# Weight stream of a recommender kernel: each transfer fetches its rows as a left and a right half

## The chip, the cores and the metric

The kernel runs on one Trainium2 chip, on all 8 of its cores (cores 0 to 3 are one die, 4 to 7 the other). Each core takes 128 of the 1024 samples and works alone; nothing is exchanged between cores. The metric is the device time of the slowest core, in microseconds (us).

A core has five engines with their own instruction streams: TensorE (PE; PEld is its weight load), VectorE (DVE), ScalarE (ACT), GpSimd (POOL) and SyncE (SP). Sixteen DMA engines per core move data between DRAM (HBM) and the on-chip memory SBUF, which has 128 partitions.

## The reference

Each sample becomes a vector `x0` of D = 41 * 64 = 2624 numbers: two looked-up rows, 13 numeric features times a row each, 26 looked-up category rows. Then come four cross layers with full 2624 x 2624 weights, a dense tower of four layers, and one logit:

```python
x = x0
for i in range(4):
    x = x0 * (x @ Wc[i] + bc[i]) + x
h = relu(x0 @ W0 + b0)                      # 2624 -> 1024
for i in range(3):
    h = relu(h @ Wh[i] + bh[i])             # 1024 -> 1024
y = sigmoid(concat([x, h]) @ Wf + bf)
```

Everything is float32. The weights are about 134 MB, and every core reads all of them.

## The kernel before, in words

The weights are cut on the host into 112 tiles (the list `TILES`), in the order in which the core uses them, and laid one behind the other in DRAM as one flat array, `stream`. A tile is 128 rows of weights (one per partition) by up to 2626 columns, or several narrower slabs of 128 rows side by side. It is stored row by row as the partitions want it: partition 0's columns, then partition 1's, and so on. 114 transfers bring the 112 tiles, as two late tiles (the 1024-column ones) come in two transfers each. Sixty transfers have 2624 columns (1312 KB), 29 have 2048 (1024 KB), six 2626, four 2560, the rest fewer. All widths are even.

- **SP** (line 341) issues every weight transfer, in the order of `TILES`, into a ring `raw` of 7 slots of 2640 columns. Before it issues tile i it waits until PE is through with tile i - 7 (`s_pe`). The few other transfers of SP stand between them: the small inputs (line 314), the biases written to DRAM in two parts (line 319) and read back as rows (lines 325, 330 and 337), and the result at the end.
- **ACT** (line 449) waits for the transfer and rounds the tile to a "head" `w_hi` (4 slots).
- **DVE** (line 563) subtracts the head from the raw tile, which leaves the rest `w_lo` in the place of the raw tile.
- **PE** (line 642) multiplies: per 128-row slab and column chunk, head times head, head times rest of the activations, rest times head, all added up in PSUM. The chunks are 438 or 512 columns wide.
- **POOL** gathers the 28 embedding rows per sample at the start, through a DMA queue of its own.

Transfers, slots and waits are plain counts in the program; no scheduler moves anything. The phases in order are: the numeric part of cross layer 0 and of the dense layer, the rest of both, cross layers 1 and 2 with the dense tower between, and cross layer 3 in transposed form (phases N3 and L3) with the logit at the end. The last transfers, from L3, are narrow: four of 1024 columns, two of 1408, one of 1356 and one of 452.

Of the kernel before, what the change touches and what calls it, by code (L numbers as in the profile page):

```python
# [5 lines left out]
P = 128  # L6
# [134 lines left out]
PIECES_BEFORE, PE_BEFORE, AT_STREAM = [0], [0], [0]  # L141
# [77 lines left out]
def pe_after(i):  # L219
    return PE_BEFORE[i + 1]  # L220
# [8 lines left out]
def build(nc, stream, table, small_in, fold, out):  # L229
# [5 lines left out]
    with ExitStack() as ctx:  # L235
        def sb(name, shape, dt=f32):
            return ctx.enter_context(nc.sbuf_tensor(name, shape, dt))
# [4 lines left out]
        raw = sb("raw", [P, RAW, SLOT])  # L242
# [3 lines left out]
        h = sb("h", [P, MLP])  # L246
# [52 lines left out]
        def slot(buf, i, a, b, where=slice(0, P)):  # L299
            return buf[where, i % buf.shape[1], a:b]  # L300

        def loaded(i, col):

            ph, t = TILES[i]
            if i in IN_LOADS:
                return s_load[(i, [n for n, (a, b) in enumerate(ph.transfers(t)) if a <= col < b][0])], 16
            return s_raw[i % RAW], 16 * len([j for j in range(i % RAW, i + 1, RAW) if j not in IN_LOADS])
# [4 lines left out]
        @block.sync  # L312
        def _(sp):
            sp.dma_start(small[:], small_in).then_inc(s_small, 16)
            for i, (ph, t) in enumerate(TILES):
                if i == SP_BIAS_OUT:
                    sp.wait_ge(s_bias_split, 2)
                    for part_no, b in enumerate((bias_hi, bias_lo)):
                        sp.dma_start(bias_dram[part_no].rearrange("(p c) -> p c", c=P),
                                     b[0:N_BIAS_ROWS].bitcast(f32)).then_inc(s_bias_out, 16)  # L320
                if i == SP_FW_BIAS:
                    sp.wait_ge(s_bias_out, 32)
                    for name, fw, n in (("M", fw_dense, MLP), ("L0", fw_cross, D)):
                        r0 = BIAS_ROW0[name] * P
                        sp.dma_start(fw[FW_ROWS:P, 0:n].bitcast(f32), bias_dram[:, r0:r0 + n]).then_inc(s_fw_bias, 16)
                if i == SP_ROWS:
                    for name, p0, n, w in (("L1", L1_AT, N_CROSS, XB), ("L2", L2_AT, N_CROSS, XB), ("H", H_AT, N_HB, BANK)):
                        r0 = BIAS_ROW0[name] * P
                        for part_no in range(2):
                            sp.dma_start(rows[p0 + part_no * n:p0 + (part_no + 1) * n, 0:w].bitcast(f32),  # L330
                                         bias_dram[part_no, r0:r0 + n * w].rearrange("(c k) -> c k", k=w)
                                         ).then_inc(s_rows, 16)
                if i >= RAW:
                    sp.wait_ge(s_pe, pe_after(i - RAW))
                if i == SP_L3_BIAS:
                    r0 = BIAS_ROW0["L3"] * P
                    sp.dma_start(fw_cross[FW_ROWS:P, 0:L3_COLS].bitcast(f32), bias_dram[:, r0:r0 + L3_COLS]
                                 ).then_inc(s_l3_bias, 16)
                for a, b in ph.transfers(t):
                    src = stream[AT_STREAM[i] + P * a:AT_STREAM[i] + P * b].rearrange("(p c) -> p c", p=P)  # L340
                    sp.dma_start(slot(raw, i, a, b), src).then_inc(loaded(i, a)[0], 16)
            sp.wait_ge(s_res, 1)
            sp.dma_start(out.rearrange("p c -> c p"), res[:]).then_inc(s_stored, 16)
            sp.wait_ge(s_stored, 16)
# [227 lines left out]
        def _(pe):  # L572
# [55 lines left out]
            def slabs_of(ph, t):  # L628
                return [(pos, j * ph.width(t) - ph.at[ph.spans[t][0]]) for j, (_, pos) in enumerate(ph.tiles[t])]
# [15 lines left out]
            def piece_with(i, c, off):  # L645
                ph, t = TILES[i]
                a = off + ph.at[c] - (ph.at[ph.n_chunks // 2] if in_second_half(ph, t, c) else 0)
                return PIECES_BEFORE[i] + 1 + [n for n, (_, b) in enumerate(ph.pieces(t)) if a < b][0]
# [272 lines left out]
```

## Time and profile before

| | us |
|---|---|
| median of 3 runs | 419.89 |
| lowest, highest | 419.18, 448.54 |
| profiled execution, span of the slowest core (core 3) | 418.4 |
| spans of the 8 cores | 413.1 to 418.4 |
| busy PE, DVE, ACT, POOL on core 3 | 383.2, 330.6, 273.7, 50.5 |

The profiled execution's own time on the host's clock is not listed beside it; its span is 1.5 us under the median of the runs, and these 1.5 us are taken as what lies around the span.

How to read the page: busy time is the sum of an engine's instructions; a matmul's end is modelled, so a busy PE is not PE at its peak. The 40 slices give busy shares in tenths. The DMA share is the mean busy share of the 16 DMA engines, where "busy" is the time that the packets took, waiting for data included. A packet is what one DMA engine moves for one descriptor; here a weight packet is one partition's row of a transfer. The chain of waits follows the work that ended last back to the start, through whatever released each step.

### The profile page before, as it was taken

To read this page: it belongs to the slowest core of one execution; us is meant where nothing else is said; L and a number is where in the kernel's file an instruction comes from. 1 tells how busy PE (TensorE), PEld (TensorE's weight loads), DVE (VectorE), ACT (ScalarE), POOL (GpSimd) and SP (SyncE) were. 2 spreads that over 40 slices of the span, in tenths; PEclk is the share of its full clock that TensorE was granted. 3 is DMA by queue.
4 is the path that set the end of the run, shared out by engine and by line. 5 is a ranking of instruction groups with operands and counts; after the bars stand their busy time and mean duration, and the time that the engine had idled before them with its cause. 6 is when DMAs were issued, how large, how long until landed. Compare 5 with 4: busy or idle time off the path is not lost.

```text
span 418.4 us, 4549 instructions; the slowest of 8 cores (413.1 to 418.4 us)
## 1 busy us (share of the span) xinstructions
PE 383.2 (92%) x1806; PEld 320.8 (77%) x1806; DVE 330.6 (79%) x241; ACT 273.7 (65%) x227; POOL 50.5 (12%) x37
## 2 busy tenths in 40 slices
PE   0887689999999999999998999999999998899997
PEld 0565377978878998998886998988986766688776
DVE  1568767778687986878988797788869888899795
ACT  3566457565565875768866675866858776766673
POOL 3888820000000000001110000200000000000000
PEclk9989679999999999999999999999999999999999
DMA  7999999999999999999999999999999999999980
GB/s 228 326 322 310 263 344 344 338 345 340 338 348 345 344 333 334 344 342 336 336 341 348 346 334 339 336 338 348 320 320 345 339 352 332 339 339 348 322 289 16
DMA packets 17855, 135.46 MB, mean 324 GB/s; under 512 B 2357, under 2 KB 2758, under 8 KB 5158
## 3 DMA queue, kind: packets, MB, share of 16 engines
q1 hardware_dynamic: 16910, 134.19, 94.9%
q0 software_dynamic: 896, 0.92, 1.4%
q8 instruction: 15, 0.25, 0.2%
q10 hardware_dynamic: 28, 0.05, 0.0%
q14 instruction: 6, 0.05, 0.0%
HBM read 135.03 MB, written 0.13 MB: 323 GB/s over the span
## 4 chain that ended last, share of the span: by engine, by line
PE 45%; DMA 38%; DVE 9%; ACT 6%; issue 1%; SPq 0%; ACTq 0%; DVEq 0%
PE ps L642 43%; DMA raw<-stream 38%; DVE w_lo L563 7%; ACT w_hi L449 6%; PE ps L593 1%; DVE x L491 1%; PE ps L600 1%; DVE xT_hi L480 1%; ACT wfh L396 0%; PE ps L764 0%; ACT f_blocks L380 0%; PE ps L697 0%; PE ps L614 0%; ACT x0T_hi L402 0%; DVE x L508 0%
## 5 line engine op out<-in xcount | busy, mean ns | idle before, releaser
L563 DVE TENSOR_TENSOR w_lo<-raw,w_hi 128x2624 fp32r<-128x2624 f32 (+9 forms) x150 | 291.0, 1973 | 75.8 <-ACT w_hi L449 75.6
L449 ACT CAST w_hi<-raw 128x2624 fp32r<-128x2624 f32 (+9 forms) x150 | 242.3, 1645 | 102.1 <-DMA raw<-stream 98.4
L642 PE MATMUL ps<-w_hi,xT_hi 128*128 128x438 f32 (+3 forms) x252 | 59.3, 369 | 1.7 <-ACT w_hi L449 1.7
L642 PE MATMUL ps<-w_lo,xT_hi 128*128 128x438 f32 (+3 forms) x252 | 58.3, 364 | 1.0 <-DVE w_lo L563 0.9
L642 PE MATMUL ps<-w_hi,x0T_hi 128*128 128x512 f32 (+4 forms) x194 | 57.7, 375 | 1.0 <-ACT w_hi L449 0.9
L642 PE MATMUL ps<-w_hi,xT_lo 128*128 128x438 f32 (+3 forms) x252 | 57.4, 361 | 0.0
L642 PE MATMUL ps<-w_hi,x0T_lo 128*128 128x512 f32 (+4 forms) x194 | 56.3, 367 | 0.0
L642 PE MATMUL ps<-w_lo,x0T_hi 128*128 128x512 f32 (+4 forms) x194 | 51.2, 376 | 2.9 <-DVE w_lo L563 2.8
L642 PEld LDWEIGHTS ps<-w_lo,xT_hi 128*128 128x128 f32 (+1 forms) x252 | 45.8, 188 | 5.8 <-DVE w_lo L563 3.2
L642 PEld LDWEIGHTS ps<-w_hi,xT_hi 128*128 128x128 f32 (+1 forms) x252 | 45.0, 189 | 6.5 <-issue 4.0
L642 PEld LDWEIGHTS ps<-w_hi,xT_lo 128*128 128x128 f32 (+1 forms) x252 | 46.4, 188 | 2.7
L642 PE MATMUL ps<-w_hi,f_blocks 128*128 128x512 f32 (+6 forms) x98 | 28.7, 431 | 16.2 <-ACT w_hi L449 14.7
L351 POOL DMA_INDIRECT x<-table,idx_ok x28 | 41.9, 1497 | 13.1 <-issue 7.3
L642 PEld LDWEIGHTS ps<-w_lo,x0T_hi 128*128 128x128 f32 x194 | 34.2, 189 | 11.3 <-DVE w_lo L563 7.7
L642 PEld LDWEIGHTS ps<-w_hi,x0T_hi 128*128 128x128 f32 x194 | 36.3, 191 | 8.1 <-issue 3.4
L642 PEld LDWEIGHTS ps<-w_hi,x0T_lo 128*128 128x128 f32 x194 | 36.1, 189 | 4.5
L642 PE MATMUL ps<-w_lo,f_blocks 128*128 128x512 f32 (+6 forms) x98 | 29.2, 435 | 9.2 <-DVE w_lo L563 9.0
L642 PEld LDWEIGHTS ps<-w_hi,f_blocks 128*128 128x128 f32 (+1 forms) x98 | 18.2, 216 | 23.2 <-issue 20.9
L642 PEld LDWEIGHTS ps<-w_lo,f_blocks 128*128 128x128 f32 (+1 forms) x98 | 18.2, 217 | 17.1 <-DVE w_lo L563 15.4
L365 POOL TENSOR_TENSOR wfh<-x0T_hi,x0T_lo 128x512 f32<-128x512 f32 (+1 forms) x4 | 5.9, 1476 | 150.8 <-ACT h L425 111.3
L642 PE MATMUL ps<-w_hi,hT_hi 128*128 128x512 f32 x48 | 19.7, 410 | 0.0
L402 ACT CAST xT_hi<-ps 128x512 fp32r<-128x512 f32 (+1 forms) x12 | 6.4, 534 | 19.8 <-PE ps L593 19.8
(73 smaller groups left out, 182.6 us busy)
## 6 DMA issues: line engine op xcount, KB each, us to landing
raw<-stream SPq DMA_DIRECT2D x60, 1312.0 KB, 17.9
raw<-stream SPq DMA_DIRECT2D x29, 1024.0 KB, 16.4
raw<-stream SPq DMA_DIRECT2D x6, 1313.0 KB, 18.7
raw<-stream SPq DMA_DIRECT2D x4, 1280.0 KB
raw<-stream SPq DMA_DIRECT2D x4, 512.0 KB, 15.2
raw<-stream SPq DMA_DIRECT2D x3, 656.0 KB
raw<-stream SPq DMA_DIRECT2D x2, 867.0 KB, 12.8
raw<-stream SPq DMA_DIRECT2D x2, 704.0 KB
```

Source lines behind the costliest of these rows:

```text
L351: nc.gpsimd.indirect_dma_start(out=x0[:, at:at + EMB], out_offset=None, in_=table, in_offset=bass.IndirectOffsetOnAxis(ap=idx_ok[:, j:j + ...
L365: nc.gpsimd.tensor_tensor(y_tmp[:, 0:(b - a) * P], heads, rests, ALU.add).then_inc(s_y_sum, 1)
L402: nc.scalar.copy(st_hi[stationary(kind)][:, a:b, :].rearrange("p t c -> p (t c)"), z).then_inc(s_head[kind], 1)
L449: nc.scalar.copy(slot(w_hi, i, a, b), slot(raw, i, a, b)).then_inc(s_hi, 1)
L480: nc.vector.tensor_tensor(kept[block2], z[block2], kept[block2], ALU.subtract).then_inc(s_fw, 1)
L491: nc.vector.scalar_tensor_tensor(x[:, a:b], z, 1.0, x0[:, a:b], ALU.add, ALU.mult).then_inc(s_x, 1)
L563: nc.vector.tensor_tensor(slot(w_lo, i, a, b), slot(raw, i, a, b), slot(w_hi, i, a, b), ALU.subtract).then_inc(s_lo, 1)
L593: mm = nc.tensor.transpose(ps[:, TURN_BANK, j * P:(j + 1) * P], src[:, col:col + P], ident)
L600: return nc.tensor.matmul(ps[:, ph.bank0 + c, 0:w], sel[k, mark, :], rows[k, 0:w], start=start, stop=False, skip_group_check=not start)
L642: return nc.tensor.matmul(ps[:, ph.bank0 + c, 0:n], st[where, pos, :], moving[where, a:a + n], start=start, stop=stop, skip_group_check=ph ...
```

## The change: two half-width blocks per transfer

On the host, each transfer's block of `stream` is split into its left and right columns, and the two halves are stored one after the other, each row by row. A transfer's access pattern then has three levels instead of two: partition, half, column. Source and destination are both read that way, so the row that a partition receives is the same, in the same place in the slot. Each transfer still moves the same bytes with one instruction and one semaphore; the pieces of a row are half as long (5248 bytes instead of 10496 for the 2624-column tiles).

```diff
@@ SP's stream
                 for a, b in ph.transfers(t):
-                    src = stream[AT_STREAM[i] + P * a:AT_STREAM[i] + P * b].rearrange("(p c) -> p c", p=P)
-                    sp.dma_start(slot(raw, i, a, b), src).then_inc(loaded(i, a)[0], 16)
+                    src = stream[AT_STREAM[i] + P * a:AT_STREAM[i] + P * b].rearrange("(h p c) -> p h c", h=2, p=P)
+                    sp.dma_start(slot(raw, i, a, b).rearrange("p (h c) -> p h c", h=2), src).then_inc(loaded(i, a)[0], 16)
@@ the host's layout
-        blocks += [tile[:, a:b].reshape(-1) for a, b in ph.transfers(t)]
+        blocks += [half.reshape(-1) for a, b in ph.transfers(t) for half in np.split(tile[:, a:b], 2, axis=1)]
```

Instructions and their order are the same on PE, DVE, ACT and POOL. On SP only the shapes of the weight transfers differ; the first rows of its stream, before (-) and after (+):

```order
-L341 DMA raw<-stream 128x2624 x5
-L341 DMA raw<-stream 128x1312
+L341 DMA raw<-stream 128x2x1312 x5
+L341 DMA raw<-stream 128x2x656
```

No transfer changed its place among the others; each has 256 pieces in place of 128.

## Rows read from the trace of the kernel before

**Rows 1.** The page: span, busy times, and DMA share and rate in 40 slices.
```profile
span 418.4 us, 4549 instructions; the slowest of 8 cores (413.1 to 418.4 us)
...
PE 383.2 (92%) x1806; PEld 320.8 (77%) x1806; DVE 330.6 (79%) x241; ACT 273.7 (65%) x227; POOL 50.5 (12%) x37
...
DMA  7999999999999999999999999999999999999980
GB/s 228 326 322 310 263 344 344 338 345 340 338 348 345 344 333 334 344 342 336 336 341 348 346 334 339 336 338 348 320 320 345 339 352 332 339 339 348 322 289 16
```
**Rows 2.** The page, DMA queues: packets, MB, share of 16 engines.
```profile
DMA packets 17855, 135.46 MB, mean 324 GB/s; under 512 B 2357, under 2 KB 2758, under 8 KB 5158
...
q1 hardware_dynamic: 16910, 134.19, 94.9%
```
**Rows 3.** DMA view: issues, count, KB each, median us from issue to landing.
```profile
raw<-stream SPq DMA_DIRECT2D x60, 1312.0 KB, 17.9
raw<-stream SPq DMA_DIRECT2D x29, 1024.0 KB, 16.4
...
raw<-stream SPq DMA_DIRECT2D x1, 226.0 KB, 10.7
```
**Rows 4.** The tile `raw` on SP: instructions, ns (least/median/most) of one.
```profile
L341 SPq DMA_DIRECT2D raw<-stream x114: 327/328/8481, 1.2 to 399.9; - x114
```
**Rows 5.** SP's own waits: us in total, times, longest.
```profile
SPq L341 <- PE ps L642: 346.7, 102, 12.6
```
**Rows 6.** Waits of the engines, the same columns.
```profile
ACT w_hi L449 <- DMA raw<-stream: 98.4, 76, 4.4
```
**Rows 7.** The page: the chain that ended last, by engine.
```profile
PE 45%; DMA 38%; DVE 9%; ACT 6%; issue 1%; SPq 0%; ACTq 0%; DVEq 0%
```
**Rows 8.** Stretches of core 3: length, busy (count), PEclk, DMA share, GB/s.
```profile
48.00:51.00 3.00, 2.06 (x6) 0.81 (x4) 2.97 (x6) 1.33 (x1) 2.19 (x4) 0.50 1.01 158
70.00:90.00 20.00, 19.60 (x96) 17.13 (x96) 15.47 (x7) 12.66 (x7) 0.00 (x0) 1.00 1.00 341
323.00:345.00 22.00, 20.64 (x91) 15.12 (x91) 18.98 (x18) 16.87 (x20) 0.00 (x0) 1.00 0.99 343
376.00:390.00 14.00, 14.00 (x68) 11.31 (x67) 11.90 (x13) 9.50 (x11) 0.00 (x0) 1.00 1.00 350
391.00:397.00 6.00, 6.00 (x27) 4.56 (x26) 4.58 (x5) 3.93 (x5) 0.00 (x0) 1.00 0.99 316
```
**Rows 9.** The stretch 391 to 397 on cores 0 and 5, of eight.
```profile
core 0: us, PE busy (x) PEld busy (x) DVE busy (x) ACT busy (x) POOL busy (x), PEclk, DMA share, GB/s
391.00:397.00 6.00, 6.00 (x26) 4.39 (x25) 5.33 (x7) 4.68 (x5) 0.00 (x0) 1.00 1.01 348
...
core 5: us, PE busy (x) PEld busy (x) DVE busy (x) ACT busy (x) POOL busy (x), PEclk, DMA share, GB/s
391.00:397.00 6.00, 6.00 (x26) 4.61 (x26) 4.94 (x7) 4.27 (x5) 0.00 (x0) 1.00 0.99 301
```
**Rows 10.** DMA view, core 6, 402.9 to 403.4: packets, and the queue's share.
```profile
DMA packets 41, 0.20 MB, mean 406 GB/s; under 512 B 4, under 2 KB 4, under 8 KB 41
...
q1 hardware_dynamic: 41, 0.20, 97.5%
```
**Rows 11.** DMA view, core 3, 409.4 to 411, the same columns.
```profile
DMA packets 16, 0.02 MB, mean 15 GB/s; under 512 B 3, under 2 KB 16, under 8 KB 16
...
q1 hardware_dynamic: 16, 0.02, 3.9%
```
**Rows 12.** SP in order of time: start us, us taken, instruction.
```profile
1.18 3.67 SPq L341 DMA_DIRECT2D raw<-stream  x7
...
36.30 8.48 SPq L341 DMA_DIRECT2D raw<-stream  x1
```
**Rows 13.** The chain's last pieces in order of time: start us, us, what.
```profile
385.63 15.27 PE ps L642 x64
...
400.90 13.07 PE ps L642 x68
```
**Rows 14.** Waits of the engines between 365 and 418 us.
```profile
ACT w_hi L449 <- DMA raw<-stream: 13.7, 14, 1.8
```

## The prediction
> **What bounds the kernel now.** I read the page's slices first. The DMA share stands at 9 in nearly every slice, and from the sixth slice on the rate stays between 320 and 352 GB/s almost to the end [rows 1]. PE is busy 92% of the span [rows 1], so two resources are near their limit, and the reader should ask which of them the other waits for.
>
> The queue answers. Over the whole span the packets of SP's queue fill 94.9% of the sixteen engines' time [rows 2]; in single stretches the share is 0.99 to 1.00 [rows 8]. A 1312 KB transfer lands 17.9 us after its issue [rows 3]. At 341 GB/s [rows 8] its 1.343 MB take 3.94 us, so about 4.5 transfers are queued or moving at any time. SP waits 346.7 us for PE to free a slot [rows 5], but it never lets the queue run dry. ACT waits 98.4 us for transfers to land [rows 6]. So the stream of bytes sets the pace, and PE is close behind: the chain lies on PE for 45% and on DMA for 38% of the span [rows 7].
>
> The change touches neither bytes nor instructions of the engines; what matters is the time that a DMA engine takes for two short packets in place of one long one.
>
> **How many packets more.** There are 114 weight transfers [rows 4] of 128 rows each, so 14592 packets become 29184, and the queue's 16910 packets [rows 2] should become 31502. Spread over 16 engines that is 912 more per engine.
>
> **The price of one more packet.** No stretch of this trace has the new packet lengths throughout, so I bound it.
>
> *Undisturbed packets.* In half a microsecond near the end of core 6, 41 packets move 0.20 MB at 406 GB/s and fill 97.5% of the engines' time [rows 10]; this is well above the usual rate, so these packets hardly wait for data. They take 0.975 * 16 * 500 = 7800 ns together. At the very end of core 3, 16 packets fill 3.9% of 1.6 us [rows 11], 998 ns; three are tiny (under 512 B), the other 13 are rows of the last transfer, 226 KB / 128 = 1808 bytes. Let a packet cost f plus g per byte. Then 16 f + 23504 g = 998 and 41 f + 200000 g = 7800, which gives f = 7.3 ns and g = 0.0375 ns per byte. The rounding of 0.20 MB leaves f between 5 and 9 ns. With this price the change costs 912 * 7.3 = 6.7 us per engine, if nothing hides it.
>
> *The lower end.* In 70 to 90 us, with mostly 10496-byte rows, the rate is 341 GB/s; in 323 to 345 and 376 to 390, where the transfers are the 1024 KB ones with 8192-byte rows, it is 343 and 350 [rows 8]. Shorter rows are not slower there, so the price can be zero or a little below.
>
> *The upper end.* In 391 to 397 most packets are rows of the 512 KB pieces, 4096 bytes. Between the eight cores the rate lies from 348 down to 301 GB/s, with the engines full [rows 9]; core 3 has 316 [rows 8]. The middle, 325, makes a 4096-byte packet 16 * 4096 / 325 = 202 ns and an 8192-byte packet at 346.5 (the mean of 343 and 350) 378 ns: two short ones cost 25 ns more than a long one, 912 * 25 = 22.8 us. The best core gives -2 ns, so this stretch is noisy, but it points upwards.
>
> I take 7.3 ns, because it is measured on packets themselves and lies between the ends. Part of it is hidden. In 70 to 90 us a 10496-byte packet takes 16 * 10496 / 341 = 492 ns, and undisturbed it would take 7.3 + 0.0375 * 10496 = 401 ns. So an engine waits for data 18% of the time, and a fixed price that falls into such a wait costs nothing. I count 0.82 * 6.7 = 5.5 us (bounds 0 and 22.8).
>
> A rule speaks against this change as well: by the Trainium skill, DMA: Bandwidth & Descriptors, section "Why small descriptors are slow (HBM only)", the engine's internal bus pays about 3 cycles for each packet; at the 850 MHz that the page's Specifications give, that is an estimate of 3.5 ns, or 3.2 us for 912 packets, and the sum would come to about 421. The direction agrees with the undisturbed packets [rows 10, 11]; their 7.3 ns is twice the size, and I go by the measured one.
>
> **What the end gives back.** Bytes that arrive late delay the end only as far as PE has no work in store. From 385.63 us PE works through 15.27 and 13.07 us of products nearly without a break [rows 13], while ACT waits 13.7 us for transfers between 365 and 418, never longer than 1.8 us at a time [rows 14]. So ACT is just in time and PE has a small store, about one wait of ACT. I take 2 us off (bounds 0 and 4, a little over ACT's longest wait of the whole run, 4.4 [rows 6]).
>
> **What costs nothing.** SP's issue of a transfer takes 328 ns [rows 4]. If twice the pieces doubled it, SP would lose 114 * 0.33 = 38 us of a wait of 346.7 [rows 5]; each transfer would be queued 0.33 us later behind 4.5 others, and the 17.9 us queue covers that. Without the cover it would be 38 us. The first seven issues take 3.67 us [rows 12]; doubled, the first transfer would still be moving. Behind the biases, one issue took 8.48 us [rows 12]: the queue was full there, and with twice the descriptors SP may be held longer. What stands behind it are only further weight transfers and the bias rows, and a full queue means that the engines have work. If some of the engines should run dry, the nearest row is the dip to 158 GB/s in 48 to 51 us [rows 8], worth 3 * (1 - 158/341) = 1.6 us; I put zero and keep up to 2 us for the range. Landing times are counted from issue to the last byte, and the number of transfers, waits and slots is the same.
>
> **The sum.** The profiled span is 418.4 us; the median of the runs, 419.9, is 1.5 above it. 418.4 + 1.5 + 5.5 - 2 = 423.4, so 423: +0.8%, below what a measurement of this kernel can tell from no change with certainty (I use 2%, from 411.5 to 428.3).
>
> **The rivals.**
>
> 1. *Nothing moves (419 to 421).* The engines wait because all the cores together draw what the memory gives, and then the price falls into those waits entirely. For it: the rate is nearly the same for 10496 and 8192 bytes [rows 8], and hardly moves in 35 slices [rows 1]. Against it: 301 to 325 GB/s on short rows [rows 9]. The same time results if the hardware joins the halves again, so that the packet count stays at 16910; the two blocks lie apart in DRAM, which speaks against that. Chance 0.20.
> 2. *Slower: short packets stream worse than their undisturbed price (429 to 441).* The place is every weight transfer. The mechanism is that a stall for data is paid per packet and not per byte; its price is up to the 25 ns of 391 to 397, which gives 419.9 + 22.8 - 2 = 440.7. Half of it, 12.5 ns, gives 419.9 + 11.4 - 2 = 429.3. It decides from (8.4 + 2) / 0.912 = 11.4 ns on. For it: the engines are full in that stretch and still slow [rows 9]. Against it: the spread between cores, and that transfers are shorter there too. Chance 0.23.
> 3. *Faster (408 to 416).* The 350 GB/s in 376 to 390 is 2.6% above the 341 of the long rows [rows 8]. If another halving gave as much again over the whole stream of some 408 us, that would be 10.6 us, 409; if only the 38% of the span on which the chain lies on DMA [rows 7] gains, 159 * 0.026 = 4.1 us, 416. PE, busy 14.00 of 14 us in the same stretch, speaks for the smaller gain. Chance 0.07, of which 0.05 below 411.5. In its section "iDMA fabric — 4 AXI ports for 8 engines, asymmetric across TPBs" the same page of the Trainium skill, DMA: Bandwidth & Descriptors, reports about 702 GB/s for two cores that read one memory stack together in rows of 4 KiB; that would be 351 per core. The trace has 301 to 348 on such rows [rows 9] and does not bear it out.
>
> **How the numbers follow.** My forecast, that the price is paid in part (421 to 428.3), has 0.50, rival 1 has 0.20, rival 2 has 0.23, rival 3 has 0.07. Slower by over 2% is rival 2: 0.23. Faster by over 2% is the larger share of rival 3: 0.05. The rest is 0.72. The range reaches from 417, which leaves out most of rival 3, to 433, which takes in the lower half of rival 2.
>
> **What would show it.** Each step has its line in the page of the changed kernel: about 31500 packets on SP's queue; the DMA share still near 1.00 in 70 to 90 us with a rate of about 337 GB/s (5.5 us of some 408); ACT's wait for transfers up by 3 to 6 us from 98.4; PE's, DVE's and ACT's busy times as before. SP's issues may be longer, without any gap in the DMA slices. I am wrong if the rate in the middle is the same or higher, if it is below 330, if new gaps in the DMA share appear where SP is held, or if the packet count has not moved.

## The result and the profile after

The changed kernel takes 428.86 us (median of 4 runs, 427.66 to 430.1) against 419.53 us for the kernel before in the same set: a ratio of 1.0227, 95% interval 1.0203 to 1.0251, so slower by 9.3 us. Times here are medians of all runs, and ratios leave out the few that fell into a slower state of the chip, like the 448.54 us of one run of the kernel before. The prediction said 423, within what can be told from no change. The time lies in its range of 417 to 433, but the kernel is slower beyond the interval, which the prediction had given a chance of 0.23. The profiled execution's span rose from 418.4 to 428.3 us.

The page of the changed kernel on its slowest core, 7; these lines answer to [rows 1, 2, 7]:

```profile
span 428.3 us, 4549 instructions; the slowest of 8 cores (421.7 to 428.3 us)
...
PE 386.9 (90%) x1806; PEld 324.0 (76%) x1806; DVE 331.3 (77%) x241; ACT 274.0 (64%) x227; POOL 50.3 (12%) x37
...
GB/s 220 316 287 290 304 323 334 325 326 339 333 335 339 322 339 338 325 337 337 320 349 328 329 338 332 332 339 322 339 326 336 331 329 326 333 340 324 320 281 8
DMA packets 32447, 135.46 MB, mean 316 GB/s; under 512 B 2357, under 2 KB 3142, under 8 KB 32422
...
q1 hardware_dynamic: 31502, 134.19, 94.7%
...
PE 42%; DMA 39%; DVE 9%; ACT 7%; issue 1%; SPq 1%; ACTq 0%; DVEq 0%
```

The queue has 31502 packets for the same 134.19 MB, which is the count that the prediction worked out: 912 more per engine. They fill 94.7% of a span that is 9.9 us longer, so the engines are as full as before and for longer. PE, DVE and ACT are busy for nearly as long as before, so they do no extra work. The slices spread from 320 to 349 where they were 320 to 352, but there are more low ones.

Next, the issues (KB each, median us to landing), SP's issuing row (ns least/median/most of one, first and last start), ACT's wait over the whole span and, in the last line, from 365 us on (total us, times, longest):

```profile
raw<-stream SPq DMA_DIRECT2D x60, 1312.0 KB, 19.3
```

```profile
L341 SPq DMA_DIRECT2D raw<-stream x114: 367/368/8502, 1.2 to 409.2; - x114
```

```profile
ACT w_hi L449 <- DMA raw<-stream: 102.5, 80, 4.5
```

```profile
ACT w_hi L449 <- DMA raw<-stream: 18.7, 18, 2.7
```

A large transfer lands 1.4 us later than the 17.9 of [rows 3]. SP's issue of twice the pieces takes 368 ns in place of 328 [rows 4]. The last transfer is issued at 409.2 us, where it was 399.9 [rows 4]: 9.3 us late, and the end of the span comes 9.9 us late. ACT's wait grew by 4.1 us in all [rows 6]; from 365 us on it grew by 5.0, from 13.7 [rows 14], so before that it did not grow. The chain's last two entries (start, us, what) show the same thing. Before, PE was at the end of its chain from 385.63 us on [rows 13]; now a transfer stands in it until 408 us:

```profile
389.24 19.12 DMA raw<-stream
410.79 13.07 PE ps L642 x68
```

Single stretches on core 7, with the columns of [rows 8] (the last two are DMA share and GB/s):

```profile
70.00:90.00 20.00, 19.03 (x94) 16.55 (x93) 14.33 (x7) 12.15 (x8) 0.00 (x0) 1.00 0.99 324
323.00:345.00 22.00, 19.71 (x99) 14.92 (x98) 18.76 (x18) 15.86 (x17) 0.00 (x0) 1.00 0.99 332
376.00:390.00 14.00, 13.21 (x65) 10.57 (x63) 11.84 (x14) 8.31 (x10) 0.00 (x0) 1.00 0.99 331
391.00:397.00 6.00, 6.00 (x31) 4.62 (x30) 6.00 (x7) 4.98 (x6) 0.00 (x0) 1.00 1.00 326
```

The first is below the 330 at which the prediction called itself wrong, but these rows scatter by 8 GB/s, and those before by 34, so no price of a packet should be read from them. The stretch from 70 to 390 us is long enough. Its queue row (packets, MB, share of 16 engines), first of the kernel before, core 3, then of the changed one, core 7:

```profile
q1 hardware_dynamic: 12824, 108.50, 99.7%
```

```profile
q1 hardware_dynamic: 23485, 106.14, 99.4%
```

Sixteen engines have 5120 us there. Before, a megabyte took 0.997 * 5120 / 108.50 = 47.05 us of packet time at 118.2 packets; now it takes 0.994 * 5120 / 106.14 = 47.95 us at 221.3. That is 0.90 us for 103.1 packets, or 8.7 ns for each further one. Over 912 packets this makes 7.9 of the 9.3 us. The other 1.4 us are the time between packets: if one counts whole engine time instead of packet time (5120 / 108.50 and 5120 / 106.14), a further packet costs 10.2 ns, and 912 * 10.2 = 9.3 us. Each core shows it: over 70 to 390 us the eight lie at 338 to 341 GB/s before and at 332 to 334 after. The two queue rows are of the slowest core of each run; the means of all eight give a little less, 8.5 ns by packet time and 9.5 by engine time, or 7.8 and 8.7 us.

### The profile page after: what moved, and what is told of

Same layout as the page of the kernel before. It is cut to its first block, busy times and chain, and to the rows that moved or that the text cites. A ratio compares the mean times of both kernels' runs of the same rounds, so it can differ in the third digit from the quotient of the medians.

```text
span 428.3 us, 4549 instructions; the slowest of 8 cores (421.7 to 428.3 us)
## 1 busy us (share of the span) xinstructions
PE 386.9 (90%) x1806; PEld 324.0 (76%) x1806; DVE 331.3 (77%) x241; ACT 274.0 (64%) x227; POOL 50.3 (12%) x37
## 3 DMA queue, kind: packets, MB, share of 16 engines
q1 hardware_dynamic: 31502, 134.19, 94.7%
## 4 chain that ended last, share of the span: by engine, by line
PE 42%; DMA 39%; DVE 9%; ACT 7%; issue 1%; SPq 1%; ACTq 0%; DVEq 0%
PE ps L642 40%; DMA raw<-stream 39%; DVE w_lo L563 7%; ACT w_hi L449 6%; PE ps L593 1%; DVE xT_hi L480 1%; SPq L341 1%; DVE x L491 1%; PE ps L600 1%; ACT xT_hi L387 0%; PE ps L764 0%; ACT f_blocks L380 0%; DVE x0T_lo L473 0%; DVE hT_lo L473 0%; PE ps L614 0%
## 5 line engine op out<-in xcount | busy, mean ns | idle before, releaser
L642 PE MATMUL ps<-w_hi,xT_hi 128*128 128x438 f32 (+3 forms) x252 | 61.4, 379 | 3.1 <-ACT w_hi L449 2.9
L642 PE MATMUL ps<-w_hi,xT_lo 128*128 128x438 f32 (+3 forms) x252 | 58.6, 366 | 0.0
L642 PEld LDWEIGHTS ps<-w_hi,xT_hi 128*128 128x128 f32 (+1 forms) x252 | 46.3, 194 | 8.5 <-issue 5.8
L642 PEld LDWEIGHTS ps<-w_hi,xT_lo 128*128 128x128 f32 (+1 forms) x252 | 47.6, 193 | 2.9
L642 PEld LDWEIGHTS ps<-w_lo,x0T_hi 128*128 128x128 f32 x194 | 34.2, 188 | 11.2 <-DVE w_lo L563 7.4
L642 PEld LDWEIGHTS ps<-w_hi,f_blocks 128*128 128x128 f32 (+1 forms) x98 | 18.3, 216 | 26.3 <-issue 24.1
## 6 DMA issues: line engine op xcount, KB each, us to landing
raw<-stream SPq DMA_DIRECT2D x60, 1312.0 KB, 19.3
```

What stands on the lines that cost most here:

```text
L642: return nc.tensor.matmul(ps[:, ph.bank0 + c, 0:n], st[where, pos, :], moving[where, a:a + n], start=start, stop=stop, skip_group_check=ph ...
```

## The experiments

The theory after the result: every further packet costs a DMA engine about 10 ns (8.4 in the first expectations), wherever it lies, and the full queue passes that on to the end without any discount. The rivals: the two halves lie far apart in DRAM, and the jump costs; the halves start at addresses that are not multiples of 256 bytes; SP's longer issues leave the engines short of work; the loss arises only in the start or only in the network's mix of engines; and the prediction's own steps, that part of the price hides in waits for data and that the end gives some back.

The first four kernels ran on a chip on which PE was granted a lower clock (means of 0.84 to 0.93 of full speed) and the kernel before took 441.31 us; only their times are in this table, and the same four, run on another chip, are what is read below. On the first chip the same edits cost less (4.2 us for adjacent halves, 9.6 for quarters); no run shows why. The ratios are to the kernel before on the same chip.

| kernel | packets more per engine | us | before | ratio [95%] | ns per packet |
|---|---|---|---|---|---|
| the change | 912 | 428.86 | 419.53 | 1.0227 [1.0203, 1.0251] | 10.4 [9.3, 11.5] |
| halves adjacent | 912 | 428.03 | 418.09 | 1.0240 [1.0211, 1.0268] | 11.0 [9.7, 12.3] |
| halves padded to 256 B | 912 | 428.48 | 418.28 | 1.0248 [1.0224, 1.0272] | 11.4 [10.3, 12.5] |
| quarters | 2608 | 442.9 | 418.09 | 1.0629 [1.0572, 1.0686] | 10.1 [9.2, 11.0] |
| halves from tile 20 on | 752 | 425.19 | 418.09 | 1.0172 [1.0143, 1.0201] | 9.6 [8.0, 11.2] |
| halves up to tile 19 | 160 | 420.24 | 418.09 | 1.0052 [1.0029, 1.0074] | 13.6 [7.6, 19.3] |
| whole rows far apart | 0 | 418.48 | 418.28 | 1.0008 [0.9991, 1.0025] | |
| two tiles per transfer | -189 | 422.98 | 418.28 | 1.0116 [1.0091, 1.0142] | |
| the same with 22 pairs, ring of 8 | -198 | 425.73 | 423.34 | 1.0050 [1.0027, 1.0073] | |
| ring of 8 alone | 0 | 424.02 | 423.34 | 1.0013 [0.9979, 1.0048] | |
| first chip: halves adjacent | 912 | 445.51 | 441.31 | | |
| first chip: quarters | 2608 | 450.89 | 441.31 | | |
| first chip: whole rows apart | 0 | 442.33 | 441.31 | | |
| first chip: padded halves | 912 | 446.38 | 441.31 | | |

The price per packet is the ratio less 1, times the time before, over the packets.

**Where the halves lie.** In the first kernel the two halves of a row stand side by side in DRAM, with a gap of 64 numbers so that they stay two packets. In the second the rows of a run of tiles are interleaved, so that each row of a transfer is whole but lies a run's width from the next:

```diff
-src = stream[AT_STREAM[i] + P * a:AT_STREAM[i] + P * b].rearrange("(p c) -> p c", p=P)
+src = stream[at:at + P * (b - a + 2 * GAP)].rearrange("(p h c) -> p h c", h=2, p=P)[:, :, 0:(b - a) // 2]
```

```diff
+rows_in = stream[AT_STREAM[run[0]]:AT_STREAM[run[-1] + 1]].rearrange("(p n c) -> p n c", p=P, n=len(run))
+src = rows_in[:, i - run[0], :]
```

> Each row is still read as two halves, so the packet count is that of the changed kernel (31502), but the two halves of a row lie next to each other in DRAM, 256 unused bytes apart, instead of half a transfer apart. Theory A (each further packet costs a DMA engine a fixed time, about 8.4 ns, wherever it lies): as slow as the changed kernel, 427 to 430 us, ratio to the kernel before 1.02 to 1.025. Theory B (the jump between two blocks in DRAM is what costs): 419 to 421 us, ratio 1.00. Theory C (odd half rows begin off a 256-byte border): half of the rows do so here too, so again 427 to 430.

> The two halves of a row lie next to each other in DRAM, 256 unused bytes apart; 31502 packets as in the changed kernel. Theory A (each further packet costs a DMA engine about 8.4 ns, wherever it lies): as slow as the changed kernel where the stream sets the pace, ratio 1.02 to 1.025 (427 to 430 us). Theory B (the jump between two blocks costs): ratio 1.00.

> Whole rows as in the kernel before, same packet count (16910), but the rows of a transfer no longer lie one behind the other in DRAM: the rows of up to 12 following tiles of the same width are interleaved, so that an engine jumps by up to 126 KB after each packet. Theory A: like the kernel before, 418 to 421 us, ratio 1.00. Theory B (jumps cost): slower, up to the 428.9 of the changed kernel, ratio 1.01 to 1.025.

> Whole rows, 16910 packets as before, but the rows of up to 12 following tiles interleaved in DRAM, so that an engine jumps by up to 126 KB after each packet. Theory A (price per packet alone, by now about 10 ns from the quarters): ratio 1.00, 418 to 420 us. Theory B (jumps cost): above 1.01.

Adjacent halves are as slow as the change (+10.0 us by the ratio), and whole rows far apart cost nothing (1.0008). So it is not the jump: the packets count. The queue row of the second from 70 to 390 us is that of the kernel before:

```profile
q1 hardware_dynamic: 12834, 108.54, 99.7%
```

The first also speaks on SP. Its issue takes 540 ns against the change's 368, and the time is no longer:

```profile
L343 SPq DMA_DIRECT2D raw<-stream x114: 539/540/6892, 1.2 to 406.7; - x114
```

**Where the halves start.** Here each half is padded, so that every packet starts at a multiple of 256 bytes:

```diff
+def pitch(n):
+    return (n // 2 + 63) // 64 * 64
...
+src = stream[at:at + 2 * P * pitch(b - a)].rearrange("(h p c) -> p h c", h=2, p=P)[:, :, 0:(b - a) // 2]
```

> The changed kernel with each half row padded in DRAM to a multiple of 256 bytes (5376 instead of 5248 for most), so that every packet begins on such a border; the padding is not read. Theory A: like the changed kernel, 427 to 430 us. Theory C (the odd rows' starts cost): faster than the changed kernel by what the starts cost, at most back to 420.

> The changed kernel with each half row padded in DRAM to a multiple of 256 bytes, the padding not read. Theory A: as slow as the changed kernel, ratio 1.02 to 1.025. Theory C (odd rows beginning off such a border cost): clearly under 1.02.

It is as slow (+10.4 us by the ratio), so the starting addresses are not the cause.

**Twice the dose.** Four pieces per row, or two where the width does not divide by four:

```diff
+n = parts_of(b - a)
+src = stream[AT_STREAM[i] + P * a:AT_STREAM[i] + P * b].rearrange("(h p c) -> p h c", h=n, p=P)
```

> Four blocks per transfer (two for the few widths that four does not divide): 2608 packets per engine more than before, where the changed kernel has 912 more. Theory A: the cost grows with the packets, 2608 * 8.4 ns = 21.9 us and at least the 1.5 us of the start, 441 to 447 us, ratio 1.05 to 1.065. Theory B: four blocks instead of two, more jumps, 430 to 445, not told apart by this one. Theory D (part of the price is hidden in waits for data, as I had forecast): less than in proportion, under 438.

> 2608 packets per engine more than before instead of 912. Theory A: 2608 * 8.4 ns = 21.9 us and at least the 1.5 us of the start: 441 to 447 us, ratio 1.05 to 1.065. Theory D (waits for data hide a share of each price): under 438.

The 2608 packets cost 26.3 us, 10.1 ns each (24.8 us and 9.5 ns by the medians): the loss grows with the number of packets, and the price does not fall with the dose. From 70 to 390 us the queue has

```profile
q1 hardware_dynamic: 42244, 102.81, 99.0%
```

By packet time that is (0.990 * 5120 / 102.81 - 47.05) / (410.9 - 118.2) = 7.7 ns per further packet, and by engine time 8.9. Here most of SP's issues are long (median 3325 ns), and its wait for PE falls from 346.7 us [rows 5] to 248.1; a full queue that holds SP would do this. The share falls to 99.0% only, so even this hold hardly leaves an engine without work:

```profile
L346 SPq DMA_DIRECT2D raw<-stream x114: 367/3325/7016, 1.2 to 422.3; - x114
```

The price in this stretch is not quite one number. The means of the eight cores, against the whole rows far apart on the same chip, give 7.5 ns by engine time for adjacent halves, 8.8 for padded ones and 9.3 for quarters. Over all their packets that is about 7, 8 and 24 us of the losses of 10.0, 10.4 and 26.3; the other 2 to 3 us arise outside this stretch. The queue row of the adjacent halves:

```profile
q1 hardware_dynamic: 23694, 106.94, 100.0%
```

**Which part of the stream.** The change only from tile 20 on (`n = 2 if i >= 20 else 1`), and only before it (`i < 20`):

```diff
+n = 2 if i >= 20 else 1
...
+src = src.rearrange("(h p c) -> p h c", h=2, p=P)
```

> Only the tiles from number 20 on (issued after some 60 us) are read in halves, the first 20 as before: 94 transfers, 752 packets per engine more. Theory A: 752 * 8.4 ns = 6.3 us, 425 to 427 us, ratio 1.013 to 1.018. If the start is what costs (SP held by a full queue in the first 60 us): ratio 1.00 to 1.005.

> Only the first 20 tiles are read in halves: 160 packets per engine more. Theory A by its price alone: 1.3 us; with the 1.5 us by which the changed kernel's trace falls behind in its first 35 us, 2 to 3 us in all at the most, ratio 1.003 to 1.007. If the start is what costs: ratio 1.015 to 1.02.

They cost 7.2 and 2.2 us, and their sum, 9.4, is about the whole change. The first 20 tiles, where POOL's gathers run beside the stream, may pay more per packet, but the interval of 7.6 to 19.3 ns does not show it. So neither part is the place of the loss; both pay for their packets.

**The other way.** If packets cost 10 ns, longer rows should gain. 21 pairs of full tiles become one transfer each, with rows twice as long, 189 packets fewer per engine (168 of them rows), worth 1.9 us:

```diff
-sp.wait_ge(s_pe, pe_after(i - RAW))
+sp.wait_ge(s_pe, pe_after(FOLLOW.get(i, i) - RAW))
...
+two = raw[:, i % RAW:i % RAW + 2, :].rearrange("p s c -> p (s c)")[:, 0:n]
+sp.dma_start(two, src).then_inc(loaded(i, a)[0], 16)
```

> The opposite of the change: 21 pairs of neighbouring 2624- or 2626-column tiles come in one transfer each, a row of 21000 bytes into two neighbouring slots (slots of 2626 columns, so that they touch). 21 * 8 = 168 packets per engine fewer, 21 transfers fewer. Theory A: 168 * 10 ns = 1.7 us faster, ratio 0.996, if nothing else moves. Against it: the first tile of a pair can be used only when both have landed, and the pair is issued only when both slots are free, up to 3.9 us later; where ACT waits for that the kernel gets slower, ratio up to 1.01.

It is slower by 4.7 us. The queue row, 70 to 390 us:

```profile
q1 hardware_dynamic: 9662, 107.49, 97.6%
```

While the engines have work they move 107.49 / (320 * 0.976) = 344 GB/s, against 340 for the kernel before by the same sum. That is 1.2%, where the packets saved would give 0.5%, so it is no measure of their price. But the share has fallen from 99.7 to 97.6%: a pair is issued only when two slots are free, and the queue runs low. Two more kernels give the ring 8 slots and take a head away (`RAW, HEADS = 8, 3`), with and without the pairs:

> The transfers of two tiles at once again (22 pairs, 176 packets per engine fewer), but with a ring of 8 slots and 3 heads in place of 7 and 4, in the same memory. If the earlier loss with pairs came from the coarser ring, the eighth slot wins back its 1.2%, and against the same ring without pairs the packets saved give 1.5 to 2 us (ratio between the two 0.995 to 0.997). If the third head is what ACT lacks, both kernels with it are slower than before.

> The control for the pairs with 8 slots: the kernel before with 8 slots and 3 heads (slots of 2626 columns), every tile by itself, the packets as before. If the stream alone sets the pace, ratio 1.00 to 1.005 to the kernel before; if the heads are short, up to 1.02.

With the longer ring the pairs have a share of 99.3%, and still the kernel is not faster than its control (1.0050 against 1.0013, with intervals that overlap). The 1.5 to 2 us that were expected between the two did not come: 425.73 against 424.02 us. So that fewer packets save time is not shown in the network, and what else the pairs cost stays open. No version here beats the kernel before.

**The stream alone.** This kernel issues 128-row transfers into 8 slots on SP and nothing else. The phases of the DRAM part have rows of 20992, 10496, 5248, 2624 and 1312 bytes; then come copies within SBUF with pieces of 10496, 5248 and 2624 bytes:

```python
PHASES = [("dram", 2, 1, 20), ("dram", 1, 1, 40), ("dram", 1, 2, 40), ("dram", 1, 4, 40), ("dram", 1, 8, 40),
          ("sbuf", 1, 1, 40), ("sbuf", 1, 2, 40), ("sbuf", 1, 4, 40)]
```

> Only a stream, none of the network is computed: on all 8 cores SP keeps 8 slots of 2624 columns filled as fast as transfers land, first with rows of 20992 bytes (20 transfers into two slots each), then with whole rows of 10496, halves, quarters and eighths of them (40 transfers each, from DRAM), and last whole rows, halves and quarters copied from SBUF to SBUF. Theory A (a fixed 8 to 9 ns per packet comes on top of the wait for data and is not hidden in it): from a whole row's 492 ns, rates of about 344 GB/s for the double rows, 341 whole, 335 halves, 324 quarters, 304 eighths; from SBUF, where nothing waits for DRAM, about 420, 411 and 397 by the undisturbed price. Theory D (the memory sets the rate and the price falls into its waits): 340 in all DRAM phases, as an undisturbed eighth (56 ns) would still allow 375.

Its stretches on core 0 (us, POOL busy, PEclk, DMA share, GB/s), one per phase:

```profile
50.00:150.00 100.00, 0.00 (x0) 1.00 1.00 341
200.00:300.00 100.00, 0.00 (x0) 1.00 1.00 336
350.00:450.00 100.00, 0.00 (x0) 1.00 1.00 334
500.00:600.00 100.00, 0.00 (x0) 1.00 0.99 318
700.00:800.00 100.00, 0.00 (x0) 1.00 0.99 296
860.00:940.00 80.00, 0.00 (x0) 1.00 1.01 424
1010.00:1050.00 40.00, 0.00 (x0) 1.00 1.02 424
1160.00:1260.00 100.00, 0.00 (x0) 1.00 0.98 292
```

With the engines full (96.6% or more on every core in the DRAM phases) and no other work on the core, the rate falls with every halving. The means of the eight cores are 340.3, 336.5, 333.0, 318.1 and 295.1 GB/s. With 16 engines, 20992 bytes per engine take 987.0, 998.1, 1008.6, 1055.9 and 1138.2 ns, so the prices per further packet are 11.1 (1 more), 5.2 (2 more), 11.8 (4 more) and 10.3 ns (8 more). If the price fell into waits for data, the rate would have stayed at 340. The first step also answers a rival that the padded halves leave, that a half row costs because its length is no multiple of 256 bytes: 20992 and 10496 both are, and the further packet costs 11.1 ns.

**With the memory less loaded.** The same stream on 116 rows uses only 4 of the 16 engines per core; then three turns of whole and half rows on all 16:

```python
# phase: rows (partitions) of one transfer, pieces of its row, transfers
PHASES = [(116, 1, 24), (116, 2, 24), (116, 4, 24), (116, 8, 24)] + 3 * [(128, 1, 30), (128, 2, 30)]
```

> Again only a stream, none of the network is computed. First transfers of 116 rows from DRAM, which should run on 4 of a core's 16 DMA engines (116 = 4 * 29), so that the memory has less than a third of the load: whole rows of 10496 bytes, halves, quarters, eighths, 24 transfers each. Then transfers of 128 rows on all 16 engines, 30 with whole rows and 30 with halves in turn, three times. Theory F (a fixed time per packet that an engine pays whenever it reads DRAM): by the undisturbed packets, 394, 201, 105 and 56 ns, four engines give about 107, 104, 100 and 94 GB/s. Theory M (the price comes only where the memory is at its limit): about 107 GB/s in all four. On 16 engines both expect the 336 and 333 GB/s of the first stream, in all three turns, if that difference is real.

The queue rows on core 3 for 1, 2, 4 and 8 pieces, over 150, 200, 150 and 150 us:

```profile
q1 hardware_dynamic: 1582, 16.04, 25.2%
...
q1 hardware_dynamic: 4115, 21.23, 25.4%
...
q1 hardware_dynamic: 5919, 15.40, 25.9%
...
q1 hardware_dynamic: 11125, 14.53, 26.5%
```

At 107 GB/s the memory gives less than a third of what it gave above. Four engines take 4 * 10496 bytes in 392.6, 395.5, 408.9 and 433.4 ns, so a further packet costs 2.9, 6.7 and 6.1 ns. There is a price without a loaded memory, and under load it is larger. The turns on 16 engines of the same run, whole and half in alternation:

```profile
1200.00:1250.00 50.00, 0.00 (x0) 1.00 1.00 343
1300.00:1350.00 50.00, 0.00 (x0) 1.00 1.00 335
1400.00:1450.00 50.00, 0.00 (x0) 1.00 1.00 339
1500.00:1550.00 50.00, 0.00 (x0) 1.00 0.99 335
1650.00:1700.00 50.00, 0.00 (x0) 1.00 1.00 339
1750.00:1800.00 50.00, 0.00 (x0) 1.00 0.99 337
```

Their means, 340.3 and 335.7, make 6.8 ns on this core. Over the eight cores the means are 342.6 and 336.2, which is 9.3 ns, close to the 9.5 of the network; the three turns by themselves give 13, 9 and 5 ns.

## Why the prediction was right and wrong

**The bound: right.** The stream sets the pace. The engines stay full, and the longer packet time moved the end by all of its 7.9 us, with 1.4 more.

**The count of packets: right**, 31502.

**The price of one: right in kind, too low.** The prediction took 7.3 ns from 57 packets of quiet moments [rows 10, 11]. The network's packet time shows 8.7, and the whole time 10.4 with its interval of 9.3 to 11.5. That 7.3 came so near was in part luck, for it hangs on where the half microsecond begins. Core 6 of the kernel before, from 402.5 to 403 us:

```profile
DMA packets 38, 0.20 MB, mean 397 GB/s; under 512 B 2, under 2 KB 2, under 8 KB 38
...
q1 hardware_dynamic: 38, 0.20, 106.3%
```

That is more packet time than sixteen engines have in half a microsecond, so in so short a window packets, bytes and time do not belong together to the nanosecond. Put into the prediction's two equations it gives -1 ns, and the window from 403 to 403.5 us (42 packets, 388 GB/s, 93.5%) gives 8. The measured price with four engines busy is 2.9 to 6.7, and the stream pays the one under load.

The bounds of 0 and 25 ns held. The upper one came from a stretch of 6 us whose cores lay between 301 and 348 GB/s [rows 9]; the lower one from two stretches of 22 and 14 us at 343 and 350 [rows 8], which were taken as a sign that short rows are no slower. But these were other stretches, and not only other rows: over the eight cores they have means of 343.5 and 346.1 before, and in the changed kernel 335.1 and 340.5. The same stretch, compared with itself, is slower with short rows.

**The share that hides: wrong.** This step took 18% off, since the engines seemed to wait for data that long, and a fixed price would fall into the wait. The wait is there: a whole row takes 393 ns with four engines busy and 499 with sixteen (16 * 10496 / 336.5). The discount is not. Under load each step costs more, not less: the first halving 5.2 and 9.3 ns in the two bare streams against 2.9 with four engines, the second 11.8 against 6.7, the third 10.3 against 6.1. Why a loaded memory makes a packet dearer is not shown.

**The 2 us given back at the end: wrong.** The last issue came 9.3 us late and the end 9.9 us. PE's store at the end was no store: ACT waits 5.0 us more after 365 us [rows 14], and the chain shows a transfer where PE's products stood [rows 13].

**SP at no cost: right.** The change adds 40 ns to an issue, and the adjacent halves, which add 212, are no slower. The hold behind the biases, 8.48 us before [rows 12], is 8.50 now.

**The sum.** With 9.3 us in place of 5.5 - 2 the prediction's own sum gives 418.4 + 1.5 + 9.3 = 429.2, and 428.86 was measured. The two wrong discounts were worth 1.2 and 2.0 us, the price the rest: 912 * (10.2 - 7.3) = 2.6. With the 8.7 us of the eight cores' mean it would be 428.6.

**The rivals.** The first, that nothing moves, fell: there are 912 packets more, and the rate in 70 to 390 us is 332 for 340. The third, faster at 350 GB/s, fell with the bare stream: rows of 5248 bytes give 333 and 336 in the two runs, below the 336 and 343 of whole rows. The page DMA: Bandwidth & Descriptors of the Trainium skill, section "iDMA fabric — 4 AXI ports for 8 engines, asymmetric across TPBs", reports about 702 GB/s for two cores that stream together in rows of 4 KiB, an estimate of 351 each. The bare streams from DRAM do not bear it out: they reach 345 at most on one core over 50 us, though no phase has rows of 4 KiB. The second, slower, named the outcome (its range began at 429, just above the measured time), though its decision point of 11.4 ns assumed the 2 us from the end. Without them it is 8.4 / 0.912 = 9.2 ns, and 10.2 is above it. Its mechanism, a stall paid per packet, fits a price that grows with the load, but the runs do not separate it from other ways in which a loaded memory could make packets dearer.

In the section "Why small descriptors are slow (HBM only)" the same page of the Trainium skill gives a fixed cost of about 3 cycles per packet; at the 850 MHz of its Specifications that is an estimate of 3.5 ns. The direction agrees with every run with shorter rows from DRAM, and so does the size at the light load for halves (2.9 ns), while at full load the measured 10 ns is three times that.

**Left open**: why packets are dearer under load; why the bare stream's step from whole to half rows costs 5.2 ns in one run and from 5 to 13 in the turns of another; why the network pays about 1 us beyond its packets' time, and where the 2 to 3 us lie that the other kernels lose outside 70 to 390 us.

## What to carry to other kernels

Where a DMA queue is always full, count the packets that an edit adds, multiply by the price measured under load (here about 10 ns per packet and engine, with 16 engines full) and put the whole of it on the end; give no discount for waits inside the packets or for slack at the end unless a row shows engines without work. Take a packet's price from a stretch of hundreds of microseconds, since 6 to 22 us scatter by more than the effect. A row length is compared in the same stretch of two kernels, or in a bare stream, and not between two stretches of one. Do not turn the price round without a run: pairs of tiles saved 189 packets per engine and lost 4.7 us, with an emptier queue (share 97.6%), and gained nothing when a longer ring had filled it again.

## What the runs showed of the hardware

- SP's issue grows by less than the pieces: 328 ns for 128, 368 for 256 with the halves in two blocks, 540 with the halves side by side. With 512 pieces it takes 367 ns at the least and 3325 at the median.
- Copies within SBUF move 421 to 425 GB/s in pieces of 10496 bytes on all eight cores. In pieces of 5248 bytes five cores keep 420 to 424, two have 295 and one 338; in pieces of 2624 all eight lie at 286 to 305. Core 5, for the last two:

```profile
1010.00:1050.00 40.00, 0.00 (x0) 1.00 0.99 295
1160.00:1260.00 100.00, 0.00 (x0) 1.00 0.96 286
```

  By the section "Why small descriptors are slow (HBM only)" of DMA: Bandwidth & Descriptors in the Trainium skill, copies within SBUF are spared the loss; the first five cores agree for halves, the other three and all quarters do not. Why the cores differ stays open.
